# A two-layer block on eight cores: tile 0's hidden values wait in DRAM, and tile 2's gate and up products go ahead of the first down product

## The chip, the cores and the metric

The kernel runs on all 8 NeuronCores of one Trainium2 chip. Each core handles one of the 8 batch entries (2048 tokens of 1024 values) with the same program, and nothing is exchanged between cores. The metric is the device time of the slowest core, in microseconds (us). The kernel before takes 1355.9 us, the median of three runs (1355.81 to 1356.9).

## The reference

Two layers, each with a layer norm ahead, a layer norm behind and a residual sum:

```python
x = x + _layernorm(_L0_attn_ref(_layernorm(x, axis=-1), L0_attn_Wd, ..., L0_attn_Wo, L0_attn_bo), axis=-1)
x = x + _layernorm(_L0_ffn_ref(_layernorm(x, axis=-1), L0_ffn_w_gate, L0_ffn_w_up, L0_ffn_w_down), axis=-1)
```

The first layer is a state-space scan over the 2048 steps, with 1024 channels and 16 states for each; the second is a gated feed-forward net (1024 to 4096 to 1024) with three-valued weights and 8-bit activations:

```python
def step(state, inp):
    x_t, delta_t = inp
    dt = delta_t[:, :, None]
    a_bar = jnp.exp(-dt * a_pos[None])
    state = a_bar * state + dt * b_param[None] * x_t[:, :, None]
    return (state, state.sum(-1))
...
gate = jax.nn.silu(_bitlinear(x, w_gate))
up = _bitlinear(x, w_up)
return _bitlinear(gate * up, w_down)
```

`_bitlinear` rounds the weights to -1, 0 and 1 times the mean of their magnitudes, and the activations to 8 bits by the largest magnitude of each token.

## The kernel before

**Tiles.** The 2048 tokens are 16 tiles of 128. The first layer works on five chunks of 4, 4, 4, 2 and 2 tiles (512 or 256 steps). For a chunk it makes 128 scans (8 groups of 128 channels, 16 states each): ScalarE writes the decay factors (line 619), GpSimd the inputs (line 944), VectorE runs the scan along the steps (line 773), and TensorE adds four scans at a time with an identity matrix (line 449). These groups of four scans are called blocks in this document. There are 160 of them, numbered 0 to 159 in the order of the program, and they serve as its clock: a place "behind block 52" is the same place in both kernels, because the change leaves the scans alone. Blocks from 96 on have 256 steps instead of 512.

**The feed-forward net of one tile.** `gate_up(tc, grp)` makes 16 products for tile tc, 8 for each half `grp`: 4 gate and 4 up products, each of 8 matmuls of 512 columns (line 505). A product of 8 matmuls is called a step here. ScalarE takes the gate products through Silu (line 680). On VectorE `hidden` multiplies them with the up products into `s_h` (line 851, 8 for a tile), looks for the largest magnitude (line 855, 2 for a tile), and writes the quantised values over them (lines 858 to 868). `down(tc)` turns these values with 32 transposes (line 524, `p_t`), which ScalarE copies back to `s_h` (line 688), and makes 8 steps with the down weights (line 540, `p_dn`). ScalarE scales the result (`final`, line 700), and VectorE, GpSimd and an adding DMA bring the last layer norm to the output.

**Buffers.** `s_h` holds NH = 4 halves, so the hidden values of two tiles. `gid(tc, grp)` is `(2 * tc + grp) % NH`: tile 2 uses the halves of tile 0, and its first multiply waits until the down product of tile 0 is over (`t_td`). The order of the net on TensorE is g0, g1, d0, g2, d1, g3, d2 and so on to g15, d14, d15 (g for `gate_up` of both halves, d for `down`).

**Weights.** At the start every core reads the three weight matrices, in 32 slices each, twice: once for the mean of the magnitudes, once to round them (GpSimd line 984, then ScalarE line 666). Gate and up stay in the core's memory; the rounded down weights are written to DRAM slice by slice (`stores_td`), and from then on they are loaded for each tile in 8 pieces of 512 KB through four buffers (`loads_td`, `s_td`; a buffer is free when `t_td` says so). The first of these loads waits until all 32 slices are rounded and stored. All these transfers, and those of the input and the first residual, go through one queue of SyncE, in the order of the program.

**Order.** Each engine runs several generators ("lanes"), and a string of letters says whose step comes next: `ORDER_SP`, `ORDER_PE` (TensorE), `ORDER_ACT` (ScalarE), `ORDER_DVE` (VectorE) and `ORDER_POOL` (GpSimd). In `ORDER_PE`, `s` is a block of scans and `g` the next step of the net. An engine waits at the front of its program, whatever stands behind.

## Time and profile before

| what | value |
|---|---|
| median of three runs | 1355.9 us |
| the profiled execution: its own time | 1351.36 us |
| the profiled execution: span of its slowest core | 1349.8 us |
| spans of the eight cores | 1340.0 to 1349.8 us |
| mean granted TensorE clock of the cores | 0.884 to 0.893 of full speed |
| TensorE matmuls busy | 1022.3 us, 76% of the span |
| VectorE busy | 1007.6 us, 75% |
| ScalarE busy | 904.7 us, 67% |
| GpSimd busy | 797.2 us, 59% |

The profile is of one execution on the slowest core (core 4). Its span runs from the core's first instruction to its last; the execution's own time is 1.6 us more. It is 4.5 us under the median of the runs. Busy time of matmuls overlaps between neighbours, so that two matmuls that follow each other at once count a little more than the time they take together.

### The profile page before, as it was taken

To read this page: it belongs to the slowest core of one execution; us is meant where nothing else is said; L and a number is where in the kernel's file an instruction comes from. 1 tells how busy PE (TensorE), PEld (TensorE's weight loads), DVE (VectorE), ACT (ScalarE), POOL (GpSimd) and SP (SyncE) were. 2 spreads that over 40 slices of the span, in tenths; PEclk is the share of its full clock that TensorE was granted. 3 is DMA by queue.
4 is the path that set the end of the run, shared out by engine and by line. 5 is a ranking of instruction groups with operands and counts; after the bars stand their busy time and mean duration, and the time that the engine had idled before them with its cause. 6 is when DMAs were issued, how large, how long until landed. Compare 5 with 4: busy or idle time off the path is not lost.

```text
span 1349.8 us, 21119 instructions; the slowest of 8 cores (1340.0 to 1349.8 us)
## 1 busy us (share of the span) xinstructions
PE 1022.3 (76%) x5094; PEld 472.0 (35%) x5094; DVE 1007.6 (75%) x1253; ACT 904.7 (67%) x1368; POOL 797.2 (59%) x1242
## 2 busy tenths in 40 slices
PE   0445333351877489999998869999999999999995
PEld 0212100010333234444443435444444444444442
DVE  2359998866979968889899986778887887864230
ACT  2698699998788887665566777755567566742211
POOL 2475788999879868437475657575643644523001
PEclk9957755565889689999999998999999999999998
DMA  8989955789778856405257303461531522414434
GB/s 179 288 264 286 310 131 170 207 270 276 260 218 278 204 160 124 127 14 188 66 141 200 80 1 126 79 188 65 155 126 17 172 92 81 142 34 139 131 96 133
DMA packets 64571, 209.79 MB, mean 155 GB/s; under 512 B 7105, under 2 KB 11585, under 8 KB 64450
## 3 DMA queue, kind: packets, MB, share of 16 engines
q1 hardware_dynamic: 55906, 187.47, 43.5%
q0 software_dynamic: 8544, 20.97, 9.9%
q8 instruction: 43, 0.70, 0.2%
q14 instruction: 78, 0.64, 0.2%
HBM read 200.03 MB, written 20.97 MB: 164 GB/s over the span
## 4 chain that ended last, share of the span: by engine, by line
DVE 24%; PE 22%; issue 18%; ACT 13%; POOL 11%; DMA 9%; DVEq 1%; POOLq 0%; ACTq 0%; SPq 0%
DVE s_s L773 15%; PE p_gu L505 13%; POOL s_dun L944 5%; PE p_dn L540 5%; ACT p_ab L619 5%; DMA s_w<-wdT 3%; POOL stg L984 2%; DVE s_qs L855 2%; DMA s_td<-tdq 2%; PE p_b L436 2%; ACT stg L655 2%; ACT s_sg L680 1%; DVE s_h L851 1%; DVE s_bn L734 1%; PE p_y L449 1%
## 5 line engine op out<-in xcount | busy, mean ns | idle before, releaser
L944 POOL TENSOR_SCALAR s_dun<-s_uT,s_bprm 128x512 f32<-128x512 bf16 (+1 forms) x640 | 391.4, 630 | 282.2 <-DVE s_s L773 280.8
L773 DVE TENSOR_TENSOR_SCAN s_s<-p_ab,s_state,s_dun 128x512 bf16<-128x512 f32 (+1 forms) x512 | 491.4, 1002 | 67.5 <-ACT p_ab L619 34.1
L619 ACT ACTIVATE p_ab<-s_dl,s_nega 128x512 f32<-128x512 bf16 (+1 forms) x640 | 378.5, 600 | 241.6 <-DVE s_s L773 239.6
L449 PE MATMUL p_y<-s_s,s_ident 128*128 128x512 bf16 (+1 forms) x640 | 169.4, 395 | 176.6 <-DVE s_s L773 175.9
L505 PE MATMUL p_gu<-s_tu,s_q1T 128*128 128x512 fp8e4 x1024 | 235.2, 382 | 16.9 <-ACT s_sg L680 10.9
L540 PE MATMUL p_dn<-s_td,s_h 128*128 128x512 fp8e4 x1024 | 232.5, 381 | 10.2 <-ACT s_t L638 5.9
L505 PE MATMUL p_gu<-s_tg,s_q1T 128*128 128x512 fp8e4 x1024 | 233.5, 381 | 7.9 <-ACT s_q1T L646 7.9
L773 DVE TENSOR_TENSOR_SCAN s_s<-p_ab,s_dun 128x512 bf16<-128x512 f32 x128 | 150.1, 1211 | 25.1 <-ACT p_ab L619 11.9
L449 PEld LDWEIGHTS p_y<-s_s,s_ident 128*128 128x128 bf16 x640 | 60.8, 104 | 277.5 <-issue 249.0
L505 PEld LDWEIGHTS p_gu<-s_tu,s_q1T 128*128 128x128 bf16 x1024 | 98.9, 98 | 139.4 <-issue 28.8
L505 PEld LDWEIGHTS p_gu<-s_tg,s_q1T 128*128 128x128 bf16 x1024 | 100.1, 98 | 124.4 <-issue 11.8
L851 DVE TENSOR_TENSOR s_h<-s_sg,p_gu 128x512 bf16<-128x512 bf16 x128 | 85.7, 676 | 77.1 <-PE p_gu L505 62.2
L540 PEld LDWEIGHTS p_dn<-s_td,s_h 128*128 128x128 bf16 x1024 | 99.0, 98 | 126.3 <-issue 17.2
L901 POOL TENSOR_SCALAR s_ve<-s_mv 128x1 f32<-128x1 f32 x64 | 15.4, 240 | 182.6 <-DVE s_mv L737 164.4
L984 POOL TENSOR_SCALAR stg<-stg,s_wsc,s_const 128x1024 f32<-128x1024 f32 x77 | 93.9, 1222 | 8.7 <-DMA stg<-wdns 6.9
L680 ACT ACTIVATE s_sg<-p_gu,s_r1g 128x512 bf16<-128x512 f32 x128 | 78.7, 688 | 28.1 <-PE p_gu L505 27.8
L436 PE MATMUL p_b<-s_uT,s_w 128*128 128x512 bf16 (+1 forms) x320 | 72.5, 382 | 10.8 <-ACT s_t L603 7.8
L855 DVE TENSOR_REDUCE s_qs<-s_h 128x1 f32<-128x2048 bf16 x32 | 73.1, 2286 | 3.3
L688 ACT ACTIVATE s_h<-p_t 128x1024 bf16<-128x1024 int16 x64 | 61.6, 1018 | 12.5 <-PE p_t L524 12.5
L655 ACT ACTIVATE stg<-stg 128x1024 f32<-128x1024 f32 x57 | 59.5, 1044 | 13.9 <-DMA stg<-wgs 9.5
L469 PE MATMUL p_wo<-s_w,s_dl 128*128 128x512 bf16 x256 | 64.6, 398 | 5.0 <-ACT s_dl L628 1.9
L926 POOL TENSOR_TENSOR s_dl<-s_t 128x512 bf16<-128x512 f32 (+1 forms) x40 | 42.0, 1051 | 36.5 <-ACT s_t L607 30.6
(85 smaller groups left out, 1071.8 us busy)
## 6 DMA issues: line engine op xcount, KB each, us to landing
s_td<-tdq SPq DMA_DIRECT2D x128, 512.0 KB, 4.7
stg<-wgs SPq DMA_DIRECT2D x64, 512.0 KB, 5.7
stg<-wdns SPq DMA_DIRECT2D x64, 512.0 KB, 6.2
s_x<-x SPq DMA_DIRECT2D x32, 512.0 KB, 5.1
stg<-wus SPq DMA_DIRECT2D x26, 512.0 KB, 6.3
out<-s_x SPq DMA_DIRECT2D x16, 512.0 KB, 5.7
out<-s_f POOLq DMA_DIRECT2D x16, 512.0 KB, 5.6
s_w<-wdT POOLq DMA_DIRECT2D x3, 2048.0 KB, 21.4
```

The lines of the kernel that those rows point to most:

```text
L436: i = h.matmul(p_b[ec % 2][:, 0:LEN[q]], s_w[:, kc, ec * 128:(ec + 1) * 128], s_uT[:, BUF[q], kc, OFF[q]:OFF[q] + LEN[q]], start=(kc == 0) ...
L449: i = h.matmul(p_y[:, 0:ln], s_ident[:], s_s[:, (4 * u + n) % 12, 0:ln], start=(u % 4 == 0 and n == 0), stop=(u % 4 == 3 and n == 3))
L505: i = h.matmul(bank(j % 5), s_q1T[:, tc % NQT, kc, :], wt[:, 4 * grp + j % 4, kc * 512:(kc + 1) * 512], start=(kc == 0), stop=(kc == KC - 1))
L540: i = h.matmul(p_dn[:, half * 512:(half + 1) * 512], hs, s_td[:, n % 4, k4, half * 512:(half + 1) * 512], start=(kc == 0), stop=(kc == 31))
L619: h.activation(out=p_ab[:, k % 2, 0:LEN[q]], in_=s_dl[:, BUF[q], dc, OFF[q]:OFF[q] + LEN[q]], func=AF.Exp, scale=s_nega[:, k % 128:k % 128 ...
L655: h.activation(out=slice_of(i), in_=slice_of(i), func=AF.Abs, accum_out=s_acc[:, 32 * wi + j:32 * wi + j + 1]).then_inc(a_p1, 1)
L680: h.activation(out=s_sg[:, j, :], in_=bank(j), func=AF.Silu, scale=s_r1g[:, tc:tc + 1]).then_inc(a_si, 1)
L773: h.tensor_tensor_scan(s_s[:, k % 12, 0:LEN[q]], p_ab[:, k % 2, 0:LEN[q]], s_dun[:, DUN_AT[k]:DUN_AT[k] + LEN[q]], s_state[:, k % 128:k % ...
L851: h.tensor_tensor(hs[:, j * 512:(j + 1) * 512], s_sg[:, j, :], bank((4 + j) % 5), ALU.mult).then_inc(v_h, 1)
L855: step(h.tensor_reduce(qs[:, 4 + grp:5 + grp], hs, AX, ALU.max, apply_absolute_value=True))
L944: h.tensor_scalar(s_dun[:, DUN_AT[k]:DUN_AT[k] + LEN[q]], s_uT[:, BUF[q], dc, OFF[q]:OFF[q] + LEN[q]], s_bprm[:, k % 128:k % 128 + 1], 1.0 ...
L984: h.tensor_scalar(slice_of(i), slice_of(i), s_wsc[:, 2 * wi + 1:2 * wi + 2], magic_ap, ALU.mult, ALU.add).then_inc(g_mg, 1)
```

## The change

Tile 0's quantised hidden values are copied to DRAM as soon as they are ready (`stores_h`, lane `m` of SyncE), and tile 2 takes their place in `s_h`. They come back when the down product of tile 2 is over (`loads_h`, lane `n`). The net's order becomes g0, g1, g2, d1, g3, d2, d3, g4, d0, g5, d4 and from there as before (g6, d5, ...). All five order strings are written anew, all over. Of them two lines of TensorE's are shown.

```diff
 ORDER_PE = (
-    "a4b3ab5a2s3psasb2s2bsb2sb3s2ps21cscs5dcsg2sg3sgpgcdgsg2sg2sg8sg4dg3sg3sagadgsg4sasas3bsbg2bsbg2bsbg2"
+    "a4b3ab5a2s3psasb2s2bsb2sb3s2ps21cscs5dcsgpsg3sg4dgcsg3sg5sg5sg3dag3sg5sg7dgsg3sg6asag2s2absbgbsgbgbs"
...
+ASIDE = (0,)
+FFN = [("g", 0), ("g", 1), ("g", 2), ("d", 1), ("g", 3), ("d", 2), ("d", 3), ("g", 4), ("d", 0)]
+FFN += [e for tc in range(5, NC) for e in (("g", tc), ("d", tc - 1))] + [("d", NC - 1)]
+DORD = [tc for kind, tc in FFN if kind == "d"]
+DPOS = [DORD.index(tc) for tc in range(NC)]
+PAIR = [0, 1, 0, 1] + [(tc + 1) % 2 for tc in range(4, NC)]
+BACK = {0: 0}
+GONE = {2: 0}
+FREED = {0: 2}
+AFTER = {3: 1, 4: 3, 5: 0, **{tc: tc - 2 for tc in range(6, NC)}}
...
+    d_h = nc.dram_tensor("haside", [len(ASIDE), 128, 4096], I16, kind="Internal").ap()
...
         def gid(tc, grp):
-            return (2 * tc + grp) % NH
+            return 2 * PAIR[tc] + grp
+        def did(tc, grp):
+            return 2 * (BACK[tc] if tc in ASIDE else PAIR[tc]) + grp
...
+            def stores_h():
+                for tc in ASIDE:
+                    h.wait_ge(v_q2, 2 * tc + 2)
+                    h.dma_start(out=d_h[tc], in_=s_h[:, gid(tc, 0):gid(tc, 0) + 2, :].rearrange("p a b -> p (a b)").bitcast(I16)
+                                ).then_inc(d_hs[tc], 16)
+                    yield
+            def loads_h():
+                for tc in ASIDE:
+                    h.wait_ge(d_hs[tc], 16)
+                    h.wait_ge(t_td, 8 * (DPOS[FREED[tc]] + 1))
+                    h.dma_start(out=s_h[:, did(tc, 0):did(tc, 0) + 2, :].rearrange("p a b -> p (a b)").bitcast(I16), in_=d_h[tc]
+                                ).then_inc(d_hr[tc], 16)
+                    yield
...
             def down(tc):
+                at = DPOS[tc]
                 for c in range(4):
-                    if c == 0:
+                    if c == 0 and tc in ASIDE:
+                        h.wait_ge(d_hr[tc], 16)
+                    elif c == 0:
                         h.wait_ge(v_q2, 2 * tc + 2)
...
-                            if j == 0 and 2 * tc + grp >= NH:
-                                h.wait_ge(t_td, 8 * ((2 * tc + grp - NH) // 2 + 1))
+                            if j == 0 and tc in AFTER:
+                                h.wait_ge(t_td, 8 * (DPOS[AFTER[tc]] + 1))
+                            elif j == 0 and tc in GONE:
+                                h.wait_ge(d_hs[GONE[tc]], 16)
```

The down product's counters go by its place in the new order (`DPOS`, `DORD`) on every engine that waits for it.

**TensorE, from the last products of tile 1 to the first down step.** `p_gu` are the gate and up products, `p_y` the blocks, `p_lnT` the transposes of the first layer norm, `p_t` the transposes of hidden values, `p_b` the products of the third chunk's first projection, and `p_dn` down steps. Before, from the end of tile 1's products:

```order
L505 MATMUL p_gu<-s_tu,s_q1T 128x512 x8
L449 MATMUL p_y<-s_s,s_ident 128x512 x4
L524 MATMUL p_t<-s_ident,s_h 128x128 x32
L449 MATMUL p_y<-s_s,s_ident 128x512 x4
L423 MATMUL p_lnT<-s_ident,s_t 128x128 x8
L449 MATMUL p_y<-s_s,s_ident 128x512 x4
L423 MATMUL p_lnT<-s_ident,s_t 128x128 x8
L449 MATMUL p_y<-s_s,s_ident 128x512 x12
L436 MATMUL p_b<-s_uT,s_w 128x512 x8
L449 MATMUL p_y<-s_s,s_ident 128x512 x4
L436 MATMUL p_b<-s_uT,s_w 128x512 x8
L540 MATMUL p_dn<-s_td,s_h 128x512 x16
```

Now, from the last products of tile 2 (the row with x32 is theirs):

```order
L542 MATMUL p_gu<-s_tu,s_q1T 128x512 x32
L564 MATMUL p_t<-s_ident,s_h 128x128 x16
L460 MATMUL p_lnT<-s_ident,s_t 128x128 x8
L486 MATMUL p_y<-s_s,s_ident 128x512 x4
L460 MATMUL p_lnT<-s_ident,s_t 128x128 x8
L564 MATMUL p_t<-s_ident,s_h 128x128 x16
L486 MATMUL p_y<-s_s,s_ident 128x512 x8
L460 MATMUL p_lnT<-s_ident,s_t 128x128 x8
L473 MATMUL p_b<-s_uT,s_w 128x512 x8
L486 MATMUL p_y<-s_s,s_ident 128x512 x4
L473 MATMUL p_b<-s_uT,s_w 128x512 x8
L580 MATMUL p_dn<-s_td,s_h 128x512 x8
```

The place of the first down step against the blocks is the same (behind block 52), but tile 2's sixteen products, which stood behind the first down product (from block 56 to block 60), now stand ahead of it (blocks 45 to 48), and the first down step is tile 1's instead of tile 0's.

**VectorE, the same place.** `s_s<-p_ab` are scans, `s_bn` and `s_mv` statistics of a layer norm, lines 851 to 868 (893 to 910 now) the hidden values. Before, from the quantised write of tile 1 to the first multiplies of tile 2:

```order
L868 TENSOR_SCALAR s_h<-s_h,s_qs 128x2048 x2
L773 SCALAR_TENSOR_TENSOR s_s<-p_ab,s_state,s_dun 128x512 x2
L734 BN_STATS s_bn<-s_x 128x6
L735 BN_STATS s_bn<-s_x 128x6
L737 BN_AGGR s_mv<-s_bn 128x2
L773 SCALAR_TENSOR_TENSOR s_s<-p_ab,s_state,s_dun 128x512 x2
L877 TENSOR_SCALAR s_r2d<-s_q,s_wsc 128x1
L773 SCALAR_TENSOR_TENSOR s_s<-p_ab,s_state,s_dun 128x512 x40
L734 BN_STATS s_bn<-s_f 128x6
L735 BN_STATS s_bn<-s_f 128x6
L737 BN_AGGR s_mv<-s_bn 128x2
L851 TENSOR_TENSOR s_h<-s_sg,p_gu 128x512 x3
```

Now, the second half of tile 2, which stands shortly ahead of the same run of scans:

```order
L893 TENSOR_TENSOR s_h<-s_sg,p_gu 128x512 x2
L919 TENSOR_SCALAR s_r2d<-s_q,s_wsc 128x1
L893 TENSOR_TENSOR s_h<-s_sg,p_gu 128x512
L813 SCALAR_TENSOR_TENSOR s_s<-p_ab,s_state,s_dun 128x512
L893 TENSOR_TENSOR s_h<-s_sg,p_gu 128x512
L897 TENSOR_REDUCE s_qs<-s_h 128x1
L900 TENSOR_SCALAR s_qs<-s_qs,s_r1u 128x1
L902 TENSOR_SCALAR s_q<-s_qs 128x1
L904 RECIPROCAL s_qs<-s_q 128x1
L906 TENSOR_SCALAR s_qs<-s_qs,s_r1u 128x1
L910 TENSOR_SCALAR s_h<-s_h,s_qs 128x2048 x2
L813 SCALAR_TENSOR_TENSOR s_s<-p_ab,s_state,s_dun 128x512 x3
```

Tile 2's eight multiplies, two reductions and quantised write came behind scan 238 and now come between scans 190 and 198.

**SyncE, the return of tile 0.** `s_td<-tdq` are the loads of the down weights, `tdq<-s_tq` the stores of their last slices. Now:

```order
L386 DMA tdq<-s_tq 128x1024 x2
L398 DMA s_td<-tdq 128x4096 x19
L419 DMA s_h<-haside 128x4096
L398 DMA s_td<-tdq 128x4096 x4
L405 DMA out<-s_x 128x1024
```

The load of 1 MB stands between the 19th and the 20th load of down weights, so ahead of the one for the fourth step of tile 3's down product; the store of 1 MB stands in the queue behind the twelfth of the 32 stores of rounded slices.

## Rows read from the trace of the kernel before

**Rows 1.** The page: busy time (share) xinstructions, and granted TensorE clock in 40 slices.

```profile
PE 1022.3 (76%) x5094; PEld 472.0 (35%) x5094; DVE 1007.6 (75%) x1253; ACT 904.7 (67%) x1368; POOL 797.2 (59%) x1242
...
PEclk9957755565889689999999998999999999999998
```

**Rows 2.** Busy time by stretch; borders are the ends of blocks 46, 52, 60, 80, 96, 112, 159.

```profile
core 4: us, PE busy (x) PEld busy (x) DVE busy (x) ACT busy (x) POOL busy (x), PEclk, DMA share, GB/s
...
434.30:478.20 43.90, 21.43 (x113) 9.76 (x110) 41.73 (x47) 37.15 (x48) 35.73 (x52) 0.63 0.81 196
478.20:539.50 61.30, 59.36 (x266) 26.26 (x266) 44.07 (x41) 48.71 (x76) 45.61 (x61) 0.96 0.52 131
539.50:713.00 173.50, 167.10 (x857) 77.04 (x854) 154.08 (x183) 107.14 (x142) 95.39 (x152) 1.00 0.40 110
713.00:833.10 120.10, 96.88 (x547) 49.73 (x547) 102.95 (x114) 91.00 (x159) 73.63 (x125) 0.96 0.31 93
833.10:933.60 100.50, 96.90 (x529) 48.03 (x528) 79.66 (x126) 63.27 (x109) 66.55 (x128) 1.00 0.44 118
933.60:1200.30 266.70, 254.33 (x1396) 126.28 (x1394) 215.03 (x331) 172.08 (x290) 124.83 (x252) 1.00 0.34 103
1200.30:1349.80 149.50, 127.61 (x676) 60.27 (x676) 46.42 (x78) 34.95 (x41) 25.96 (x38) 0.97 0.42 120
```

**Rows 3.** Waits of VectorE, 434.3 to 478.2 us: total us, times, longest.

```profile
DVE s_s L773 <- ACT p_ab L619: 1.1, 4, 0.4
```

**Rows 4.** TensorE in order of time, 471 to 490 us: start, length, idle before it.

```profile
471.47 1.87 PE L449 MATMUL p_y<-s_s,s_ident 128*128 128x512 bf16 x4 [2.88 <-DVE s_s L773]
...
479.26 3.57 PE L436 MATMUL p_b<-s_uT,s_w 128*128 128x512 bf16 x8 [1.02 <-DMA s_w<-wdT]
...
485.46 3.62 PE L540 MATMUL p_dn<-s_td,s_h 128*128 128x512 fp8e4 x16
```

**Rows 5.** Groups by line, whole span: count | busy us, mean ns | idle before.

```profile
L851 DVE TENSOR_TENSOR s_h<-s_sg,p_gu 128x512 bf16<-128x512 bf16 x128 | 85.7, 676 | 77.1 <-PE p_gu L505 62.2 <-ACT s_sg L680 14.7
L680 ACT ACTIVATE s_sg<-p_gu,s_r1g 128x512 bf16<-128x512 f32 x128 | 78.7, 688 | 28.1 <-PE p_gu L505 27.8
L855 DVE TENSOR_REDUCE s_qs<-s_h 128x1 f32<-128x2048 bf16 x32 | 73.1, 2286 | 3.3
...
L680 ACT ACT_TABLE_LOAD x29 | 37.2, 1283 | 1.2 <-PE p_gu L505 0.7
...
L734 DVE BATCH_NORM_STATS2 s_bn<-s_x 128x6 f32<-128x512 f32 x32 | 21.9, 685 | 46.4 <-POOL s_x L965 25.7 <-DMA s_x<-x 14.2 <-POOL s_t L914 6.4
```

**Rows 6.** VectorE in order of time, the quantised write of one tile.

```profile
548.16 0.27 DVE L858 TENSOR_SCALAR s_qs<-s_qs,s_r1u 128x1 f32<-128x1 f32 x1
...
549.39 1.42 DVE L868 TENSOR_SCALAR s_h<-s_h,s_qs 128x2048 int16<-128x2048 bf16 x2
```

**Rows 7.** TensorE in order of time behind the last block.

```profile
1224.26 1.89 PE L469 MATMUL p_wo<-s_w,s_dl 128*128 128x512 bf16 x8 [1.13 <-ACT s_f L700]
...
1228.14 7.07 PE L505 MATMUL p_gu<-s_tg,s_q1T 128*128 128x512 fp8e4 x32
1235.05 7.07 PE L505 MATMUL p_gu<-s_tu,s_q1T 128*128 128x512 fp8e4 x32
```

**Rows 8.** ScalarE in order of time: the last slice of down weights.

```profile
461.56 1.13 ACT L666 ACTIVATE s_tq<-stg,s_const 128x1024 fp8e4<-128x1024 f32 x1
```

**Rows 9.** SyncE's queue in order of time: the first loads of down weights.

```profile
471.44 41.35 SPq L377 DMA_DIRECT2D s_td<-tdq  x12
```

**Rows 10.** The page, DMA issues: count, KB each, us to landing.

```profile
s_td<-tdq SPq DMA_DIRECT2D x128, 512.0 KB, 4.7
```

**Rows 11.** Waits of VectorE, 478.2 to 539.5 us.

```profile
DVE s_s L773 <- ACT p_ab L619: 13.7, 8, 3.1
```

**Rows 12.** Waits of TensorE, 933.6 to 1200.3 us.

```profile
PE p_gu L505 <- ACT s_sg L680: 4.6, 7, 0.8
```

**Rows 13.** Waits of VectorE, 933.6 to 1200.3 us.

```profile
DVE s_h L851 <- PE p_gu L505: 21.2, 17, 1.6
```

More of the change, by code:

```diff
@@ L81 @@
+    "ws2vbs2b2s2vsbs3vs3bs2b5svs2fs3vcs3ds4vsvs2cs4dsvs4vcs4vs4vds4vfs2vs3vs4vs4vs4vscs6vs4vs3vsvs2ds4vfs"
+    "3vs4vs4vs4vs4vs4vs4vs4vs4vsfs6vs2vs2vs4vs32fs6cs6ds13cs4ds10fs40fs12cdcdf4"
 )
@@ L297, in build_nc @@
         d_pk = [SEM(f"d_pk{i}") for i in range(PARK)]
+        d_hs = [SEM(f"d_hs{i}") for i in ASIDE]
+        d_hr = [SEM(f"d_hr{i}") for i in ASIDE]
         d_tds = [SEM(f"d_tds{i}") for i in range(4)]
@@ L385, in stores_x1 @@
                     yield
-            lanes = {"x": loads_x(), "p": slices(), "q": stores_td(), "r": loads_td(), "o": stores_x1()}
+            def stores_h():
[11 more added lines that the diff above has]
+                    yield
+            lanes = {"x": loads_x(), "p": slices(), "q": stores_td(), "r": loads_td(), "o": stores_x1(),
+                     "m": stores_h(), "n": loads_h()}
             next(lanes["x"])
@@ L543, in down @@
                     i.then_inc(t_td, 1)
-                    rel[3] = rel[4] = (a_f, tc + 1)
+                    rel[3] = rel[4] = (a_f, at + 1)
                     yield
             def ffn():
-                for tc in range(NC):
-                    yield from gate_up(tc, 0)
-                    yield from gate_up(tc, 1)
-                    if tc > 0:
-                        yield from down(tc - 1)
-                yield from down(NC - 1)
+                for kind, tc in FFN:
+                    if kind == "g":
+                        yield from gate_up(tc, 0)
+                        yield from gate_up(tc, 1)
+                    else:
+                        yield from down(tc)
             lanes = {"a": first_ln(), "b": delta(), "s": sums(), "c": out_proj(), "d": q1_turn(),
@@ L684, in q2_turn @@
             def q2_turn():
-                for tc in range(NC):
+                for at, tc in enumerate(DORD):
                     for c in range(4):
-                        h.wait_ge(t_qT, 4 * tc + c + 1)
-                        h.activation(out=s_h[:, gid(tc, c // 2), (c % 2) * 1024:(c % 2 + 1) * 1024],
+                        h.wait_ge(t_qT, 4 * at + c + 1)
+                        h.activation(out=s_h[:, did(tc, c // 2), (c % 2) * 1024:(c % 2 + 1) * 1024],
                                      in_=p_tT[c % 3][:].bitcast(I16), func=AF.Copy).then_inc(a_q2T, 1)
@@ L692, in final @@
             def final():
-                for tc in range(NC):
-                    h.wait_ge(t_td, 8 * tc + 8)
+                for at, tc in enumerate(DORD):
+                    h.wait_ge(t_td, 8 * at + 8)
                     h.wait_ge(v_r2, tc + 1)
-                    if tc > 0:
-                        h.wait_ge(d_o, 16 * tc)
+                    if at > 0:
+                        h.wait_ge(d_o, 16 * at)
                     else:
@@ L881, in final @@
             def final():
-                for tc in range(NC):
-                    h.wait_ge(a_f, tc + 1)
-                    stats(3, tc, s_f[:])
+                for at in range(NC):
+                    h.wait_ge(a_f, at + 1)
+                    stats(3, at, s_f[:])
                     yield
@@ L998, in final @@
             def final():
-                for tc in range(NC):
-                    nm, rs = rstd(3, tc)
+                for at, tc in enumerate(DORD):
+                    nm, rs = rstd(3, at)
                     h.tensor_scalar(s_f[:], s_f[:], nm, rs, ALU.add, ALU.mult).then_inc(g_st[3], 1)
-                    h.wait_ge(g_st[3], tc + 1)
+                    h.wait_ge(g_st[3], at + 1)
                     h.wait_ge(d_xs[tc % 2], 16 * (tc // 2 + 1))
```

62 lines of the change are left out of this document (30 added, 32 removed).

## The prediction

> **What bounds the kernel now.** I read the page first: TensorE is busy for 76% of the span and VectorE for 75% [rows 1], and the clock of TensorE in 40 slices is low in the first third and full in the rest. So the average hides two regimes, and I cut the span at blocks of scans, which both kernels share, to see which engine sets the pace in each stretch [rows 2]. The columns are the stretch, its length, the busy time of TensorE's matmuls, its weight loads, VectorE, ScalarE and GpSimd, the granted clock and DMA.
>
> Up to block 52 VectorE sets the pace. From 434.3 to 478.2 us it is busy for 41.73 of 43.9 us and waits for others for only 1.1 us [rows 3]; TensorE has 21.43 us of matmuls there, part of them at the lower of its two levels (mean granted clock 0.63), and stands idle between blocks because the next scan isn't ready [rows 4]. Behind block 52 it turns: from 478.2 to 539.5 TensorE is busy for 59.36 of 61.3 us. From 539.5 to 713.0 both are near full (167.10 and 154.08 of 173.5, VectorE with small gaps inside its chains on top), from 713.0 to 833.1 VectorE leads again (102.95 of 120.1 against 96.88), and from 833.1 to the last block TensorE does (254.33 of the 266.7 us behind 933.6). Then 149.5 us are left in which TensorE works almost alone.
>
> **The change part by part.** It changes no amount of work but two transfers. It moves work across block borders. I counted each engine's rows between the same blocks in the two order listings. A step of 8 matmuls takes 1.73 us: 32 of them start 6.91 us after one another [rows 7]. Tile 2's hidden work on VectorE is 8 multiplies of 0.676, two reductions of 2.286 [rows 5] and the quantised write with its small steps, from 548.16 to 550.81, 2.65 us [rows 6]: 5.41 + 4.57 + 2.65 = 12.6 us.
>
> *Up to block 52.* TensorE gets 16 more steps of the net (48 against 32) and VectorE the 12.6 us. TensorE's 27.6 us go into its idle time of this stretch and cost nothing themselves; without that cover they would cost all of it. ScalarE gets two Silu groups, 8 of 0.688 with four table loads of 1.283 [rows 5], 10.6 us on top of 37.15, which still fits into 43.9 + 12.6. VectorE has no room, so its 12.6 us count in full. A Silu group also keeps the exponentials back: behind block 52, where VectorE has such groups already, it waits 13.7 us for them [rows 11], the upper bound of what could come here; lower bound 0, as the same waits leave the later stretch. I take 1. **+13.5** (11 to 17, with 11 if the multiplies fall into waits).
>
> *Blocks 52 to 60.* TensorE has 31 steps there instead of 29: 3.5 us. The first down step stays behind block 52, but the last slice of down weights is now rounded later against the blocks: in ScalarE's order it stood ahead of exponential 202 and now stands ahead of 211, the last of block 52. Before, it ended at 462.69 [rows 8], the first load of down weights was issued at 471.44 [rows 9] and lands 4.7 us later [rows 10], 13.4 us after the slice in all, and nobody waited, since the step came at 485.46 [rows 4]. Now a block of 1.87 us [rows 4] and a step of 1.73 lie between, so the step could wait up to 13.4 - 3.6 = 9.8 us, or not at all if the stores are quicker without the 2 MB load of `wdT` beside them, which GpSimd now issues earlier (`W` ahead of scan 184 instead of 200). I take 3, and give back 1.5 for that load, since the step at 479.26 waited 1.0 for it and ran 3.57 us for 1.89 at the lower clock [rows 4]. **+5** (2 to 12).
>
> *Blocks 60 to 112.* In 539.5 to 713.0 VectorE has six multiplies and one reduction fewer and one set of norm statistics more (two of 0.685 [rows 5] and a small one, 1.6): -4.1 - 2.3 + 1.6 = -4.8. In 713.0 to 833.1 it has a multiply, a reduction and a quantised write fewer, -5.6. In 833.1 to 933.6, where TensorE leads, TensorE's sum is the same within 1 us, but VectorE gets some 8 us more on 79.66 of 100.5 busy; that is cover enough, and I add 1.5. **-9** (-15.5, what TensorE alone has less of, to -2, VectorE's net).
>
> *Blocks 112 to 159.* TensorE has 110 steps instead of 120, five groups of 8 transposes and one `p_wo` (1224.26 to 1228.14, 3.9 us [rows 7]) fewer. A group of transposes has a quarter of a step's columns, some 0.45 us: 17.3 + 2.2 + 3.9 = 23.4 us. VectorE has four multiplies, a reduction and a quantised write fewer (7.6), and of the next tile's first layer two sets of statistics (3.2) and a quantisation (about 2.9, an estimate from one reduction and a write): 13.7. VectorE waits for TensorE's products here, 21.2 us in 17 places [rows 13], more than TensorE for any engine (the longest entry is 4.6 [rows 12]). So TensorE's number counts, a little less than in full: **-22.5** (-24.5 to -13.7).
>
> *Behind block 159.* Three steps and two groups of transposes more, 5.2 + 0.9: **+6** (5 to 7.5).
>
> *The two transfers.* Between the store of 1 MB and the multiply that waits for it lie fifteen scans and the 12.6 us of tile 1's hidden work, and by the 512 KB row [rows 10] it takes 4.7 to 9.4 us. The load has a whole `gate_up` of 27.6 us between its release and the transposes of tile 0: nothing. But it stands in SyncE's queue ahead of the weights for the fourth down step of tile 3, which TensorE reaches some 12 us after the release (transposes, one `p_wo`, three steps, two blocks): 4.7 to 9.4 and another 4.7 make 9.4 to 14.1, so 0 to 2 us, inside the bounds above. The Trainium skill, "DMA: Bandwidth & Descriptors", section "Queues, rings and completion order", says that each DMA engine consumes a queue row's descriptors in ring order, so these loads would indeed stand behind the megabyte; no row of this kernel shows such a pair yet.
>
> **The sum**: 13.5 + 5 - 9 - 22.5 + 6 = -7.0 us, so a span of 1342.8 against 1349.8. The profiled execution lies 4.5 us under the median; taken off the median, it is 1355.9 - 7 = 1349.
>
> **The rivals.** *A. VectorE paces up to the last scan.* Then nothing is won between 112 and 159 but VectorE's 13.7: 13.5 + 5 - 2 - 13.7 + 6 = +8.8, 1364.7. It decides for slower as soon as that stretch shrinks by less than 13.5 + 5 - 9 + 6 = 15.5 us. For it: 215.03 of 266.7 busy before, and in the new order the two come closer (230 and 218 us of work). Against it: the 21.2 us in which it waits for TensorE [rows 13]. The Trainium skill, "Perfetto Trace Analysis", section "Identifying the Most-Contended Engine", judges VectorE by its occupancy and TensorE not by matmul busy time but by LDWEIGHTS busy time; here 35% [rows 1], so by that rule VectorE at 75% is the engine to relieve and this change, which relieves it of nothing, ends as A does. The trace agrees up to block 52 and not behind 833.1.
>
> *B. The down weights come late.* If the first down step waits the full 9.8 us, the middle is +12 instead of +5 and the sum is 0: 1356. For it: 13.4 us from the slice to the landed weights; against it: the stores would have fewer loads beside them.
>
> *C. More is won.* If the waits of VectorE absorb part of tile 2's work and TensorE's smaller sum counts between 60 and 112 too: 11 + 3 - 15.5 - 23.5 + 6 = -19, 1337. For it: the stretch from 539.5 to 713.0, where TensorE is the busier by the windows; against it: VectorE's chains there leave no gap of that size.
>
> *D. The change doesn't do what it says*, if tile 2's products wait for the 1 MB store or for a later input, so that they end up behind the down weights as before: 1356 to 1358. The store has more than 12.6 us for at most 9.4, so I hold this for unlikely.
>
> **How the numbers follow.** Forecast (-12 to -3): 0.47; C: 0.14; B: 0.17; A: 0.17; D: 0.05. The runs before lie within 0.08% of one another, and about 0.2% (2.7 us) is what a measurement of this kernel can tell from no change. Faster by more: the forecast and C, less a part of the forecast's edge, 0.60. Within it: most of B and D, 0.18. Slower: A and the rest, 0.22. The range reaches from near C to between B and A: 1339 to 1362. The likeliest case's own range is 1344 to 1353.
>
> **What would show it.** Right, if block 52 ends 11 to 17 us later than 478.2 with VectorE without waits up to there; if TensorE works on tile 2 between blocks 45 and 48 and loses its idle time; if block 60 ends 14 to 24 us later than 539.5, with a wait of `p_dn` for `s_td` of 0 to 6 us at the first down step; and if blocks 112 to 159 take 242 to 246 us instead of 266.7. Wrong in the way of A, if that last stretch takes over 251 us and TensorE's longest wait there is for the scans; of B, if `p_dn` waits near 10 us; of D, if tile 2's first multiply waits for the store or for its input.

## The result, and the profile after

The changed kernel takes 1341.1 us, the median of four runs (1340.0 to 1343.3), beside 1355.9 us of the kernel before on the same chip: a ratio of 0.989 (95% interval 0.988 to 0.991), 14.8 us less. On a second chip the ratio was 0.990 (0.988 to 0.991), 13.8 us of 1350.6. The forecast of 1349 us, 7 us less, had the right sign and half the size; 1341 lies inside the range of 1339 to 1362, and outside the likeliest case's own of 1344 to 1353. Ratios below leave out executions in which half of the chip ran at a lower clock; where too few were left for a ratio, the text gives the times of those left.

The profiled execution of the changed kernel took 1341.2 us, with a span of 1339.7 us on core 3. The page shows the same shares as before, and nothing of the gain:

```profile
PE 1026.2 (77%) x5094; PEld 475.4 (35%) x5094; DVE 1010.6 (75%) x1253; ACT 902.1 (67%) x1366; POOL 794.8 (59%) x1242
...
PEclk9966755556698969999999889999999999999998
```

The windows between the same borders (ends of blocks 46, 52, 60, 80, 96, 112, 159; columns as in [rows 2]) show where it went:

```profile
438.40:498.30 59.90, 43.80 (x218) 20.65 (x216) 53.60 (x67) 48.39 (x61) 37.83 (x55) 0.80 0.60 183
498.30:559.20 60.90, 60.76 (x284) 27.35 (x283) 44.79 (x42) 49.63 (x77) 44.88 (x61) 1.00 0.54 135
559.20:724.20 165.00, 155.83 (x825) 72.50 (x823) 149.11 (x178) 103.20 (x137) 96.93 (x156) 1.00 0.55 157
724.20:839.20 115.00, 96.49 (x514) 48.97 (x512) 98.59 (x107) 90.09 (x160) 78.97 (x134) 0.93 0.32 79
839.20:941.50 102.30, 96.04 (x538) 48.38 (x538) 86.78 (x142) 61.79 (x104) 64.55 (x122) 1.00 0.38 116
941.50:1184.40 242.90, 232.77 (x1258) 115.40 (x1256) 201.37 (x305) 161.90 (x280) 119.38 (x244) 0.99 0.34 98
1184.40:1339.70 155.30, 134.91 (x716) 63.81 (x714) 49.04 (x82) 35.99 (x43) 26.09 (x38) 0.96 0.40 116
```

Against [rows 2]: the stretch of blocks 46 to 52 is 16.0 us longer, and block 52 ends 20.1 us late; blocks 52 to 60 cost 0.4 us less; 60 to 112 give back 11.8, 112 to 159 give back 23.8, and the part behind is 5.8 longer. One core of one execution is a thin base: the end of block 46 differs by 6 to 8 us between the cores of one execution of before. Behind it, up to block 159, stretches in which nothing was edited repeat within 2 us, but for 60 to 112 in the changed kernel (378.6 to 382.2). The next table has, for every kernel, the end of block 46 and the length of each later stretch, each as the median over the six cores whose matmul records are complete, in us. Its last column ends with the last matmul, some 13 us ahead of the end of the span, where the last row of the windows ends.

| kernel | to 46 | 46–52 | 52–60 | 60–112 | 112–159 | behind |
|---|---|---|---|---|---|---|
| before | 430.8 | 43.9 | 60.3 | 394.1 | 266.6 | 135.7 |
| before, again (r1) | 432.3 | 43.9 | 59.6 | 394.4 | 266.8 | 135.7 |
| after | 436.4 | 59.6 | 60.8 | 382.2 | 242.7 | 140.2 |
| after, again (r2) | 434.4 | 59.5 | 60.8 | 381.5 | 242.7 | 140.2 |
| s1, early orders of before | 436.3 | 59.6 | 60.8 | 379.5 | 242.7 | 140.6 |
| x5, after, `wdT` late | 433.2 | 68.3 | 60.8 | 381.0 | 242.7 | 139.5 |
| x7, before, `wdT` early | 436.4 | 47.2 | 59.4 | 393.9 | 266.6 | 137.6 |
| x6, after, transfers doubled | 434.0 | 59.5 | 60.8 | 381.6 | 242.7 | 140.9 |
| x1, after, less VectorE in tile 2 | 433.0 | 56.9 | 60.6 | 381.0 | 242.5 | 140.6 |
| x3, after, less TensorE in tile 2 | 434.6 | 56.9 | 61.4 | 380.2 | 242.7 | 140.2 |
| x3b, before, less TensorE in tile 2 | 429.1 | 43.7 | 58.9 | 394.0 | 266.7 | 137.8 |
| x2, after, less VectorE in tile 11 | 433.6 | 59.3 | 60.8 | 379.7 | 242.7 | 140.4 |
| x4, after, less TensorE in tile 11 | 434.1 | 59.6 | 60.8 | 379.8 | 242.5 | 140.1 |
| x9, after, both in tile 11 | 433.1 | 59.6 | 60.8 | 381.1 | 241.4 | 139.6 |
| x10, before, less TensorE in tile 11 | 429.4 | 43.9 | 59.4 | 393.8 | 267.2 | 138.3 |
| y1, after, less TensorE in tiles 9–14 | 433.3 | 59.5 | 60.8 | 379.4 | 242.5 | 134.1 |
| y2, after, less VectorE in tiles 9–14 | 433.4 | 59.5 | 60.8 | 378.6 | 235.8 | 139.9 |
| y5, after, both in tiles 9–14 | 433.8 | 59.6 | 60.8 | 379.8 | 231.7 | 133.4 |
| y3, before, less TensorE in tiles 9–14 | 431.0 | 43.8 | 61.0 | 394.7 | 263.5 | 133.9 |
| y4, before, less VectorE in tiles 9–14 | 429.6 | 43.8 | 59.4 | 393.9 | 258.3 | 136.7 |

By the two pairs of unchanged kernels the change costs 15.6 to 15.7 us between 46 and 52, 0.5 to 1.2 between 52 and 60 and 4.5 behind block 159, and gains 11.9 to 12.9 up to 112 and 23.9 to 24.1 up to 159.

### The profile page after: what moved, and what is told of

The parts are those of the page before. It is cut to its first block, busy times and chain, and to the rows that moved or that the text cites. A ratio compares the mean times of both kernels' runs of the same rounds, so it can differ in the third digit from the quotient of the medians.

```text
span 1339.7 us, 21122 instructions; the slowest of 8 cores (1329.7 to 1339.7 us)
## 1 busy us (share of the span) xinstructions
PE 1026.2 (77%) x5094; PEld 475.4 (35%) x5094; DVE 1010.6 (75%) x1253; ACT 902.1 (67%) x1366; POOL 794.8 (59%) x1242
## 3 DMA queue, kind: packets, MB, share of 16 engines
q0 software_dynamic: 8544, 20.97, 10.2%
## 4 chain that ended last, share of the span: by engine, by line
PE 30%; DVE 22%; issue 16%; ACT 12%; DMA 9%; POOL 8%; DVEq 1%; SPq 0%; ACTq 0%; POOLq 0%
PE p_gu L542 16%; DVE s_s L813 14%; PE p_dn L580 6%; POOL s_dun L986 4%; ACT p_ab L659 4%; DMA s_td<-tdq 3%; PE p_y L486 3%; PE p_b L473 2%; DVE s_qs L897 2%; DMA stg<-wgs 2%; ACT s_sg L720 2%; PE p_wo L506 2%; ACT stg L695 2%; DMA s_w<-wdT 2%; DVE s_h L893 1%
## 5 line engine op out<-in xcount | busy, mean ns | idle before, releaser
L542 PE MATMUL p_gu<-s_tu,s_q1T 128*128 128x512 fp8e4 x1024 | 236.3, 383 | 16.3 <-ACT s_sg L720 11.2
L943 POOL TENSOR_SCALAR s_ve<-s_mv 128x1 f32<-128x1 f32 x64 | 15.2, 237 | 174.7 <-DVE s_mv L777 156.0
L695 ACT ACTIVATE stg<-stg 128x1024 f32<-128x1024 f32 x57 | 59.5, 1045 | 11.4 <-DMA stg<-wgs 9.9
L460 PE MATMUL p_lnT<-s_ident,s_t 128*128 128x128 bf16 x128 | 13.5, 268 | 59.4 <-POOL s_t L956 44.6
```

What stands on the lines that cost most here:

```text
L542: i = h.matmul(bank(j % 5), s_q1T[:, tc % NQT, kc, :], wt[:, 4 * grp + j % 4, kc * 512:(kc + 1) * 512], start=(kc == 0), stop=(kc == KC - 1))
```

## The experiments

**r1 and r2: both kernels once more.** No edit.

> The kernel before, profiled once more, unchanged. The prediction made its sum against one profiled execution of before (1351.4 us, 4.5 us under the median of the runs). Theory (the sum was right in kind and started from a lucky execution): this profile runs at about 1355.9 us, and its stretches are longer than those in the rows by about 4.5 us in all, spread or in one place that the view of stretches names. Rival (the profiled execution is typical of profiled executions): 1351 to 1352 us again, and the stretches agree within 1 us.

> The changed kernel unchanged, timed again beside before: 1341 us, a ratio of 0.988 to 0.991, so 12 to 16 us less than before. Its profile should again show a start that is 20 us late at block 52, and the stretch behind block 112 about 24 us shorter than in before.

The second profile of before ran at 1352.3 us beside 1351.4 of the first, its stretches within 0.7 us of the first's behind block 46, up to block 159: the rival of r1 holds by its stretches, so the rows that the sum was made from are not odd. It does not explain the 4.5 us: this run was on another chip, and lay 1.7 us above that chip's median of 1350.6. The changed kernel's second profile ran at 1337.7 us, with the stretches of its first, with block 52 on the median core 18.0 us later than in before (21.4 in the first pair). The median of before on this chip is 5.3 us less than on the first, so only ratios are compared across chips.

**s1: who makes the start late.** The changed kernel with the orders of ScalarE, VectorE and GpSimd of before up to the scans of block 37, and its own behind (TensorE's two orders are alike that far). Of GpSimd's order:

```diff
 ORDER_POOL = (
...
-    "s2ps2vsps2vsps2ps2vsp2s2ps2vsp2s2vsps2vspsps2vsps2ps2vsps2vsps2ps2vsps3ps2vsps2ps2ps2psvpspspspspvsp"
-    "spspspvsp2spspsvpspspspv2svpspspspspspspspspspspspspvspspspspvpspsps2vs2vsvcs2ds3vcs2vds2bs2vsps2vsp"
+    "s2vsps2vps2ps3vps2ps2vps2psvspsps2vps2ps2vps2ps2vps3ps2vsps2vsps2ps2vps3vps3ps2vsps2ps2ps2vsps2pspsp"
+    "svpspspspspvspspspvspv2sp2spspspspspspspspspspsvpspspspsvpspspspspvspspcsv2s2ds3vcs2vds2bs2vsps2vsp2"
```

> The changed kernel, with the orders of TensorE, ScalarE, VectorE and GpSimd of the kernel before up to the scans of block 37, and its own orders behind. Theory (4 to 5 us of the late start come from GpSimd, which has 4 more weight slices to convert in blocks 24 to 32 and is busy there without a break): those us come back, 4 to 6 us less than the changed kernel, about 1336. Rival (what is late there would have been waited for later anyway): within 1 us of the changed kernel.

Ratio to before 0.991 (0.989 to 0.992), the changed kernel's in the same runs 0.990: nothing came back. On the median core block 36 ended at 323.9 us, as in before (324.4) and not as in the changed kernel (330.5), but block 40 at 366.8 (before 360.4, after 364.7). Up to GpSimd's inputs of block 36, s1 has converted 41 slices, as before has, where the changed kernel has 45; by those of block 41 both s1 and the changed kernel have 48, and before still 41. So moving the four slices within the blocks up to 41 won nothing; whether they could stand behind them, as in before, was not tested. The theory falls, the rival holds.

**x5 and x7: the 2 MB load of `wdT`.** The change also moved GpSimd's letter for this load (`w`) from ahead of unit 200 to ahead of unit 184. x5 puts it back in the changed kernel; x7 makes this move alone in the kernel before.

```diff
 ORDER_POOL = (        # x5
-    "2s2p3cs2vsps2psvps2psp2dsvpcs3psp3vaswps3ps2pvdps2vs3psvs3pspsvpsap2saps2psvps2psvsaps4vs2vs3bsvsbs2"
+    "p2s2p3cs2vsps2psvps2psp2dsvpcs3psp3vasps3ps2pvdps2vs3psvs3pspsvpwsap2saps2psvps2psvsaps4vs2vs3bsvsb"
```

> The changed kernel, with only GpSimd's wait-and-load of the transposed down weights put back behind its unit 200 instead of unit 184, about where before has it. Theory (blocks 52 to 60 cost nothing, where 5 us were predicted, since the down weights of tile 1 were ready early and not because of this load): within 1.5 us of the changed kernel. Rival (the earlier load is what made them ready): 3 to 5 us more than the changed kernel, with a TensorE wait for s_td between blocks 52 and 60.

> The kernel before, with one edit: GpSimd issues its 2 MB load of wdT ahead of unit 184, where the change has it, instead of unit 200. Theory (in before the last down weights were already rounded when that load ran, so it delays little): 0 to 2 us less than before. Rival (the 12 to 14 us that the change wins come in the main from this load's new place, since putting it back cost the changed kernel 8 to 9 us): 6 us or more less than before.

x5 has a ratio of 0.997 (0.996 to 0.998), 0.7% or 9 us above the changed kernel. x7 has 1.007 (1.006 to 1.009), 10 us above the kernel before. In both pairs the rival or the theory is right in part at most: the load's place is worth 9 us in the changed kernel, as x5's rival says and more, but moving it alone loses 10 us and wins nothing, which neither side of x7 expected.

In x5 all of it is lost between blocks 46 and 52 (68.3 us instead of 59.6), and none between 52 and 60, where x5's rival had put it. Waits of ScalarE and VectorE there, 435.2 to 505.3 us, core 0 (what waits, what it waits for, us in total, times, longest):

```profile
ACT s_tq L706 <- DMA tdq<-s_tq: 10.6, 2, 7.4
...
DVE s_s L813 <- ACT p_ab L659: 12.4, 4, 6.2
```

and ScalarE in order of time:

```profile
463.83 2.17 ACT L706 ACTIVATE s_tq<-stg,s_const 128x1024 fp8e4<-128x1024 f32 x2
...
466.52 2.17 ACT L706 ACTIVATE s_tq<-stg,s_const 128x1024 fp8e4<-128x1024 f32 x2
...
473.36 0.69 ACT L659 ACTIVATE p_ab<-s_dl,s_nega 128x512 f32<-128x512 bf16 x1 [1.95 <-DVE s_s L813]
481.40 1.15 ACT L706 ACTIVATE s_tq<-stg,s_const 128x1024 fp8e4<-128x1024 f32 x1 [7.36 <-DMA tdq<-s_tq]
482.46 1.28 ACT L659 ACTIVATE p_ab<-s_dl,s_nega 128x512 f32<-128x512 bf16 x2
```

ScalarE wants to round a slice of down weights and has no free `s_tq`, because the store of an earlier slice has not landed; the exponentials of two scans stand behind it, and VectorE's scans wait for them. The DMA issues of x5 while the 2 MB load is under way, 460.5 to 487 us (count, KB each, median us to landing), show the crowd: the load takes 25.8 us, a 512 KB slice 19.4 and a 128 KB store 19.7.

```profile
stg<-wdns SPq DMA_DIRECT2D x5, 512.0 KB, 19.4
s_w<-wdT POOLq DMA_DIRECT2D x1, 2048.0 KB, 25.8
...
tdq<-s_tq SPq DMA_DIRECT2D x5, 128.0 KB, 19.7
```

In the changed kernel the same load takes 23.0 us, and beside it a slice takes 11.2 and a store 11.0 (core 3, DMA issues from 420 to 443.5 us):

```profile
s_w<-wdT POOLq DMA_DIRECT2D x1, 2048.0 KB, 23.0
stg<-wdns SPq DMA_DIRECT2D x4, 512.0 KB, 11.2
...
tdq<-s_tq SPq DMA_DIRECT2D x4, 128.0 KB, 11.0
```

The load falls into a stretch in which ScalarE is busy with the net and rounds few slices. Its rows from 423 to 438 us:

```profile
423.37 1.15 ACT L706 ACTIVATE s_tq<-stg,s_const 128x1024 fp8e4<-128x1024 f32 x1
...
428.66 2.43 ACT L720 ACTIVATE s_sg<-p_gu,s_r1g 128x512 bf16<-128x512 f32 x4
...
433.64 1.14 ACT L706 ACTIVATE s_tq<-stg,s_const 128x1024 fp8e4<-128x1024 f32 x1
...
435.30 1.13 ACT L706 ACTIVATE s_tq<-stg,s_const 128x1024 fp8e4<-128x1024 f32 x1
...
437.04 1.14 ACT L706 ACTIVATE s_tq<-stg,s_const 128x1024 fp8e4<-128x1024 f32 x1
```

Four slices start in the 24 us behind the issue; in before two, in x5 five to seven, in x7 five, counted on the same six cores. The kernels with two or four don't wait, those with five or more do. The program gives a reason: `s_tq` has four buffers, used in turn, so the fifth slice needs the store of the first to have landed. In the rows of x5 four slices start between 463.83 and 467.6 us, and the fifth waits until 481.40. In x7, 3.3 us are lost between blocks 46 and 52 and the rest ahead of block 46. There (core 0, 405 to 478 us) the waits are ScalarE's for the stores and VectorE's for an input behind the slices in SyncE's queue:

```profile
ACT s_tq L666 <- DMA tdq<-s_tq: 11.2, 4, 5.7
...
DVE s_bn L734 <- DMA s_x<-x: 8.7, 3, 4.0
```

**x1 and x3: what tile 2's work costs where it stands now.** In x1 the two max-reductions of tile 2 on VectorE are left out, in x3 half of the matmuls of its 8 up steps. The edits for other tiles below differ only in the numbers.

```diff
-                        step(h.tensor_reduce(qs[:, 4 + grp:5 + grp], hs, AX, ALU.max, apply_absolute_value=True))
+                        if tc != 2:
+                            step(h.tensor_reduce(qs[:, 4 + grp:5 + grp], hs, AX, ALU.max, apply_absolute_value=True))
```

```diff
-                    for kc in range(KC):
+                    nk = KC // 2 if tc == 2 and j >= 4 else KC
+                    for kc in range(nk):
...
-                                     start=(kc == 0), stop=(kc == KC - 1))
+                                     start=(kc == 0), stop=(kc == nk - 1))
```

> The changed kernel, with VectorE's two max-reductions of tile 2's hidden values left out (2 x 2.29 = 4.6 us of VectorE, blocks 46 to 49; the scales of tile 2 are then old values). Theory (VectorE sets the pace there, so its work on tile 2 counts in full, and behind block 112 nothing gives it back): block 52 ends 4 to 5 us earlier, and the kernel takes 3.5 to 5 us less than the changed kernel. Rival (the wait for ScalarE or for weights would take its place): 0 to 1.5 us less.

> The changed kernel, with 4 of the 8 matmuls left out in each of the 8 up steps of tile 2 (32 matmuls of 0.216 us, 6.9 us of TensorE, between blocks 46 and 49). Theory (TensorE's work there lies in idle time and is free): within 1.5 us of the changed kernel. Rival (it is paid in part): 3 to 7 us less.

x1: ratio 0.986 (0.984 to 0.989), 4 us less than the changed kernel's 0.990 by the middle of the intervals, which overlap. Only 2.7 us of the 4.6 are won between blocks 46 and 52 (56.9 instead of 59.6 us); the rest is within what runs differ by. x3: ratio 0.988 (0.986 to 0.990), 2.7 us less between 46 and 52, of which 0.6 are lost again up to 60. So VectorE's work counts by more than half there, and TensorE's by a third: it is not free, as the theory and the prediction had it.

**x3b, x10, x2, x4 and x9: single tiles elsewhere.** The same edits for tile 2 in before, and for tile 11 in both kernels.

> The kernel before, with 4 of the 8 matmuls left out in each of the 8 up steps of tile 2 (6.9 us of TensorE, there behind block 60). The same edit took about 2 us off the changed kernel's blocks 46 to 52. Theory (in before this work stood where TensorE sets the pace): 4.5 to 7 us less than before. Rival (work taken from one engine at one place isn't won there either, as for tile 11 in the changed kernel): within 2 us of before.

> The kernel before, with the same 32 matmuls left out for tile 11 (6.9 us of TensorE between blocks 112 and 159). In the changed kernel this edit won nothing. Theory (in before TensorE set the pace there alone, in the changed kernel it and VectorE are equally near): 4 to 7 us less than before, all between blocks 112 and 159. Rival (the stretch was bound by both engines in before too): within 2 us.

> The changed kernel, with VectorE's two max-reductions of tile 11 left out instead (4.6 us of VectorE, between blocks 112 and 159). Theory (TensorE sets the pace there): within 1.5 us of the changed kernel. Rival A of the prediction (VectorE paces up to the last scan): 3.5 to 5 us less.

> The changed kernel, with the same 32 matmuls (6.9 us of TensorE) left out for tile 11, between blocks 112 and 159. Theory (TensorE sets the pace there): 5.5 to 7 us less than the changed kernel, all of it between blocks 112 and 159. Rival A (VectorE does): within 1.5 us of the changed kernel.

> The changed kernel, with both edits of tile 11 at once: its two max-reductions on VectorE (4.6 us) and 32 of its matmuls on TensorE (6.9 us) left out. Each alone won under 1 us. Theory (the two engines pace each other there, so that only both together are won): blocks 112 to 159 take 3.5 to 5 us less, and the kernel 3 to 5 us less than the changed kernel. Rival (a third thing, such as ScalarE or the loads of the down weights, sets the pace): within 1.5 us.

x3b took 1350.2 and 1353.1 us in two executions, before on the same chip 1350.9; x10 has a ratio of 1.002 (0.999 to 1.006); x2 0.989 (0.986 to 0.992), x4 0.990 (0.987 to 0.992) and x9 0.990 (0.988 to 0.992) are as the changed kernel. In the table the stretches with the edit move by 0.7 us at most against the second profiles, but for x9's 1.3. (In before, tile 2's products stand between blocks 56 and 61, not behind block 60 as the expectation of x3b has it.) Of x2 the theory holds by its number; x4, x3b and x9 go by their rivals, and so does x10 by its stretch. TensorE is busy for 254 of 267 us between blocks 112 and 159 in before, and taking 6.9 us from it wins nothing.

**y1 to y5: five tiles in a row.** What one tile loses could be taken up by the next waits, so the same edits were made for tiles 9 to 14, of which five lie between blocks 112 and 159.

> The changed kernel, with 4 of the 8 matmuls left out in each of the 8 up steps of tiles 9 to 14: 6.9 us of TensorE a tile, 34.6 us for the five tiles between blocks 112 and 159 and 6.9 us behind. Theory (TensorE sets the pace there, and a single tile's saving is only lost in the order of the instructions): blocks 112 to 159 take 12 to 25 us less, and the part behind 5 to 7 us less. Rival A of the prediction (VectorE paces up to the last scan): that stretch changes by less than 5 us, and only the part behind block 159 shrinks.

> The changed kernel, with VectorE's two max-reductions left out for tiles 9 to 14: 4.6 us a tile, 22.9 us between blocks 112 and 159. Theory (TensorE sets the pace): that stretch changes by less than 4 us. Rival A: 12 to 23 us less.

> The kernel before, with the same matmuls left out for tiles 9 to 14 (34.6 us of TensorE between blocks 112 and 159, 6.9 us behind). Theory (TensorE sets the pace there in before more than in the changed kernel, since VectorE has more waits for it): 18 to 32 us less between blocks 112 and 159, more than the changed kernel wins by the same edit. Rival (both engines pace it): under 10 us.

> The kernel before, with VectorE's two max-reductions left out for tiles 9 to 14 (22.9 us between blocks 112 and 159). Theory (VectorE's chain is in front there, TensorE close behind: 254 us busy of 267): 5 to 10 us less between these blocks, until TensorE has no idle time left. Rival (TensorE's sum set the pace in before, as the prediction had it): under 2 us less.

> The changed kernel, with both left out for tiles 9 to 14: the two max-reductions on VectorE (22.9 us between blocks 112 and 159) and 4 of the 8 matmuls of each up step (34.6 us of TensorE there). Apart they won 7 and 0 us in that stretch. Theory (VectorE in front, TensorE 7 us behind it as the next limit): together 15 to 23 us less in the stretch. Rival (a third thing, such as ScalarE's exponentials, is the next limit): 5 to 12 us less, with VectorE's waits for ScalarE grown by the difference.

Ratios: y1 0.987 (0.984 to 0.989), y2 0.985 (0.983 to 0.987), y3 0.996 (0.994 to 0.998), y5 0.977 (0.972 to 0.982); y4 took 1342.7 and 1343.0 us in two executions, before on its chip 1352.6. Between 112 and 159 the changed kernel wins 0.2 us by 34.6 us less TensorE, 6.9 by 22.9 us less VectorE, and 11.0 by both; before wins 3.2 and 8.4. y1 goes by rival A, y2 lies between, y3 by its rival, y4 by the theory, y5 by its rival. The window of that stretch in y1 (core 4; columns as above), and VectorE's waits in it:

```profile
937.60:1180.70 243.10, 206.29 (x1108) 101.11 (x1106) 200.97 (x304) 160.26 (x278) 119.33 (x244) 0.98 0.33 98
```

```profile
DVE s_s L814 <- ACT p_ab L660: 15.4, 12, 2.3
...
DVE s_h L894 <- PE p_gu L543: 3.6, 7, 0.7
```

The same of y2 (core 3):

```profile
935.40:1171.30 235.90, 230.57 (x1258) 116.30 (x1256) 182.36 (x296) 162.46 (x281) 120.23 (x244) 0.99 0.34 100
```

```profile
DVE s_h L893 <- PE p_gu L542: 17.7, 15, 3.1
DVE s_h L893 <- ACT s_sg L720: 10.1, 5, 2.9
DVE s_s L813 <- ACT p_ab L659: 9.1, 10, 1.8
```

And of y5 (core 3):

```profile
937.00:1170.50 233.50, 204.26 (x1109) 102.79 (x1106) 182.24 (x295) 160.45 (x278) 120.61 (x244) 0.98 0.35 101
```

```profile
DVE s_s L814 <- ACT p_ab L660: 20.9, 13, 3.3
...
DVE s_h L894 <- PE p_gu L543: 5.3, 8, 1.4
```

VectorE's waits in the changed kernel itself, 941.5 to 1184.4 us:

```profile
DVE s_h L893 <- PE p_gu L542: 13.5, 11, 1.5
DVE s_s L813 <- ACT p_ab L659: 6.3, 8, 1.1
DVE s_h L893 <- ACT s_sg L720: 5.8, 6, 1.3
```

In y1 VectorE's waits for products fall by 9.9 us, and its waits for exponentials rise by 9.1: the stretch stays as it was, with TensorE idle for 37 of 243 us. In y2 the waits for products, Silu and exponentials rise by 11.3 us together, and TensorE is busy for 230.57 of 235.90. In y5 the wait for exponentials is 20.9 us. Each engine has its instructions in a fixed order, and by these waits a saving on one is spent at the next place where it waits for another.

**x6: the two transfers doubled.** The 1 MB store is issued twice, and a copy of 1 MB from DRAM to DRAM stands behind the load.

```diff
+                    h.dma_start(out=d_h2[0], in_=s_h[:, gid(tc, 0):gid(tc, 0) + 2, :].rearrange("p a b -> p (a b)").bitcast(I16)
+                                ).then_inc(d_hs[tc], 16)
...
+                    h.dma_start(out=d_h2[1], in_=d_h2[0]).then_inc(d_hr[tc], 16)
```

> The changed kernel, with its two transfers doubled: the 1 MB store of tile 0 is issued twice (to two places), and behind the 1 MB load a copy of 1 MB from DRAM to DRAM, and tile 0's transposes wait for all of it. Theory (the transfers are hidden, as predicted, 0 to 2 us): within 2 us of the changed kernel. Rival (they delay the weights behind them in the queue): 3 us or more, at the down steps of tile 3 or at tile 2's first multiply.

Ratio 0.991 (0.989 to 0.993), inside the theory's 2 us. Its blocks 46 to 52 are those of the changed kernel, so the store has room. Blocks 60 to 80 take 167.9 us instead of 165.1 to 166.2, with TensorE waiting there for the down weights behind the copy, 583 to 625 us (core 4):

```profile
PE p_dn L584 <- DMA s_td<-tdq: 3.0, 2, 2.4
```

In the changed kernel these waits are 1.0 to 2.7 us by core in the first profile and 0 to 1.8 in the second, most of it at the last step of tile 3's down product and not at the fourth that the prediction named. In before a core waits up to 2.1 us for down weights there too (540 to 640 us). So the transfers cost at most 2.7 us on a core, and how much of it is theirs was not separated.

## Why the prediction was right in sign and off in size

Three terms of the sum were mis-sized by 3 to 8 us: the first (the cost up to block 52), the second (a wait for down weights that never came) and the third (blocks 60 to 112). A fourth had the right size for a reason that the runs contradict.

**Up to block 52 (+13.5, measured 18.0 and 21.4 on the median core).** Block 52 ends later than the term's own bounds of 11 to 17 allow. Blocks 46 to 52 are 15.6 to 15.7 us longer. VectorE's busy time there grew by 11.9 us (53.60 against 41.73), close to the 12.6 counted, and its idle time by 4.1 (6.3 of 59.9 us against 2.2 of 43.9), where 1 was taken for it. Its listed waits are short (the longest entry is 2.1 us, for exponentials), so the reading that VectorE sets the pace there was too simple: x1 and x3 each won 2.7 us there. The other 2.1 to 5.6 us arose ahead of block 46, where nothing was priced; s1 shows that they don't hang on where the slices stand ahead of block 41. What they are stays open.

**Blocks 52 to 60 (+5, measured 0.5 to 1.2; in the profiled executions -0.4).** This is the step of the working that failed most clearly: "I take 3" for a wait for down weights that never came. TensorE has no wait there, and the first down step starts 6.3 us behind the first step with `wdT`, as it did in before ([rows 4]: 6.2):

```profile
493.58 3.57 PE L473 MATMUL p_b<-s_uT,s_w 128*128 128x512 bf16 x8 [1.92 <-ACT s_uT L629]
...
499.86 1.89 PE L580 MATMUL p_dn<-s_td,s_h 128*128 128x512 fp8e4 x8
```

The chain that the prediction priced at 13.4 us, from the last rounded slice to the landed weights, is 6.4 us now. ScalarE, SyncE's queue and the DMA issues from 491.88 to 494.2 us (count, KB each, us to landing) on the same core show it:

```profile
490.69 1.13 ACT L706 ACTIVATE s_tq<-stg,s_const 128x1024 fp8e4<-128x1024 f32 x1
...
494.00 8.16 SPq L398 DMA_DIRECT2D s_td<-tdq  x5
...
s_td<-tdq SPq DMA_DIRECT2D x1, 512.0 KB, 4.2
tdq<-s_tq SPq DMA_DIRECT2D x1, 128.0 KB, 2.0
```

The slice ends at 491.82, its store lands 2.0 us after its issue, the first load lands at 498.2, and the step starts 1.7 us later. In before, where the 2 MB load ran beside them, the same store took 8.6 us and the same load 7.8, so the chain was 16.5 us and not 13.4 (the prediction's 4.7 for the load is a median over the whole kernel). The DMA issues of before from 462.7 to 471.5 us, core 4:

```profile
s_td<-tdq SPq DMA_DIRECT2D x1, 512.0 KB, 7.8
tdq<-s_tq SPq DMA_DIRECT2D x1, 128.0 KB, 8.6
```

Over all cores and both profiles it is 5.3 to 7.7 us now, and was 15.0 to 16.9. So the term was sized by a chain that the change itself made some 10 us shorter. The prediction had named this outcome, "not at all if the stores are quicker without the 2 MB load of `wdT` beside them", and took 3 all the same. x5 is no test of it: its load has landed before the last slice, and the chain is 5.3 to 6.7 us there too. Its 8.7 us are near the 9.8 us of rival B, but lost elsewhere: the late slices hold ScalarE, and with it the scans ahead of block 52, and not the down step behind it. The two more steps cost little as well: in the windows TensorE has 18 matmuls more, 3.9 us by 0.216 each, its idle time falls from 1.9 to 0.1 us, and the mean granted clock rises from 0.96 to 1.00.

**Blocks 60 to 112 (-9, measured -11.9 to -12.9).** In the profiled executions 60 to 80 gained 8.5 us where VectorE's net of 4.8 was counted; VectorE's busy time did fall by 5.0, and its idle time by 3.5 on top. 80 to 96 gained 5.1 (5.6 predicted), and 96 to 112 lost 1.8 (1.5). The bounds held; the value was taken too near VectorE's. From 60 to 112 VectorE's busy time fell by 2.2 us in all and TensorE's by 12.5, so the 11.8 gained lie near TensorE's. No run thinned an engine over this stretch, so why TensorE's would count is not shown.

**Blocks 112 to 159 (-22.5, measured -24).** The number was right and the reason not, so the number was luck. "So TensorE's number counts" falls with y1: in the changed kernel 34.6 us of TensorE are worth 0.2, in before (y3) 3.2. "VectorE waits for TensorE's products" was read as TensorE being the limit; y1 shows that such a wait turns into one for ScalarE when the product comes sooner. Rival A's VectorE is nearer the limit, but at 30% (y2) and 37% (y4) of what it is relieved of. By the windows VectorE's busy time fell by 13.7 us, as counted, and its idle time from 51.7 to 41.5: 23.8 in all. TensorE's fell by 21.6, ScalarE's by 10.2 and GpSimd's by 5.5. (The prediction's "230 and 218 us of work" under rival A is wrong for VectorE: 215.03 less 13.7 is 201.3, and 201.37 was measured.) What moved out of the stretch is most of one tile's passage through all four engines, with its waits between them, not a sum on one engine; that this is why it counts in full, where the thinning of one or two engines doesn't, fits the runs but was not shown by a run of its own. The prediction set aside the rule of the Trainium skill, "Perfetto Trace Analysis", section "Identifying the Most-Contended Engine", behind 833.1 us. y1 and y2 agree with it as far as it names VectorE as the engine to relieve: in the changed kernel VectorE is busy for 83% of this stretch and TensorE's weight loads for 48%. The measured time disagrees with what the prediction drew from it, that a change that relieves VectorE of nothing ends slower.

**Behind block 159 (+6)**: 5.8 us in the profiled executions, 4.5 on the median core. **The transfers (0 to 2)**: 2.7 us at most on a core, by x6's paragraph. **D** fell: tile 2's first multiply stands between blocks 46 and 47 in the trace, with no wait for the store. **C** (19 us less) was nearer between 60 and 112 by the averages below (13.8 of its 15.5), and wrong up to block 52, where it took 11 us.

Taken together the first term was too hopeful by 4.5 to 7.9 us, and the four behind it too careful: by 3.8 to 4.5, 2.9 to 3.9, 1.4 to 1.6 and 1.5, some 10 us in all. This makes up only part of the 7.8 us that the forecast missed: the terms of the profiled pair add up to 10.1 us less, and those of the median cores to 9 and 13, because the end of block 46 varies so much. Averaged over all kernels of the table whose edit leaves a column alone, the change costs 3.6 us up to block 46, 15.7 up to 52 and 1.0 up to 60, gains 13.8 and 24.0, and costs 3.2 behind: 14.3 us less, near the 14.8 and 13.8 measured. The rest of the miss in the first pair is a matter of which execution was profiled: before's lay 4.5 us under its median, which the prediction took for both kernels, and the changed kernel's lay on it (1341.2 and 1341.1).
